# Two-layer transformer kernel: the seam between the second attention and the last mixture of experts is interleaved with both

## The edit

The first batch's division, output projection, normalisation, transposition, split and first choice of experts are put between the last 18 granules of attention; the second batch's are put in passes 0 and 1. DVE gets for pass 0, between its low parts, the choice for group 1, `denominators(1, 1)`, `divided(1, 2)`, `divided(1, 3)`, residual and statistics of groups 2 and 3 and `inverse_roots(1)`; for passes 1 and 2 the choices for groups 2 and 3. ACT standardises the second batch at the end of pass 0 and copies its turned groups in pass 1. Root and reciprocal of the variance are replaced by integer arithmetic and three Newton steps on DVE. The weights are split by POOL after the maxima of units 13 and 14. The bias of the output projection is one matmul of 512 columns instead of one of 128 for each tile. The second layer's projections come in another order, and the first loads for attention wait for 6 split tiles instead of 7. Buffers that are not alive together share room, which makes place for this.

In the diff the first `first_batch` is TensorE's, called after each granule, the second is VectorE's, run after its last maximum, and the last hunk is GpSimd's, after the maxima of unit `v`.

```diff
-                for g in range(G + 1):
-                    if g < G:
-                        seq += [(g, x) for x in ("a", "b", "q", "v")]
-                    if g:
-                        seq += [(g - 1, x) for x in ("k", "s")]
+                for g in range(0, G, 2):
+                    seq += [(g, "a"), (g, "b"), (g, "q"), (g, "v"), (g + 1, "a"), (g + 1, "b"), (g, "k"), (g, "s")]
+                    seq += [(g + 1, "q"), (g + 1, "v"), (g + 1, "k"), (g + 1, "s")]
-        half_parts = [[2 * G // 2, 2 * G], [7, 3 * G]]
+        half_parts = [[2 * G // 2, 2 * G], [3 * G // 2, 3 * G]]
...
+            def first_batch(left):
+                if left == 18:
+                    spread(0)
+                if left == 17:
+                    spread(1)
+                if left == 14:
+                    out_product(0)
+                if left == 13:
+                    out_product(1)
+                if left == 5:
+                    turn_tokens(0)
+                if left == 4:
+                    turn_tokens(1)
+                if left == 1:
+                    logits(0)
+            def out_product(g):
+                pe.wait_ge(s["norm_done1"], 2 if g == 1 else g + 1)
+                b, bank = g // 2, out_bank[g]
+                mm(PS[:, bank, :], ONES[0:1, :], BOG[0:1, b, :].unsqueeze(1).broadcast_to([1, GT, P]), start=True, stop=False)
+                for t in range(GT):
+                    at = 512 * g + P * t
+                    last = mm(PS[:, bank, P * t:P * t + P], hT[:, at:at + P], WOG[:, 1, b, :], start=False, stop=t == GT - 1)
...
-            pe.wait_ge(s["g_split"], 1)
+            pe.wait_ge(s["g_split"], 2 * E1)
-            logits(0)
+            up(0, 0)
             logits(1)
-            up(0, 0)
             for x in range(X1):
                 up(x, 1)
+                if x == 1:
+                    turn_tokens(2)
                 down(x, 0)
-                if x + 2 < X1:
+                if x == 1:
+                    turn_tokens(3)
+                if 2 <= x < X1 - 2:
                     logits(x + 2)
                 up(x, 2)
+                if x == 0:
+                    spread(2)
+                    spread(3)
+                if x == 1:
+                    logits(2)
                 down(x, 1)
...
                 up(x, 3)
+                if x == 0:
+                    out_product(2)
                 down(x, 2)
+                if x == 0:
+                    out_product(3)
+                if x == 1:
+                    logits(3)
...
+            def first_batch():
+                denominators(1, 0)
+                divided(1, 0)
+                divided(1, 1)
+                for g in range(2):
+                    residual(1, g)
+                    statistics(LNG, g)
+                inverse_roots(0)
+                for g in range(2):
+                    for t in range(GT * g, GT * g + GT):
+                        last = V.tensor_scalar(XH[:, t, :], X[:, t, :], ST4[:, t:t + 1], ST1[:, t:t + 1], ALU.subtract, ALU.mult)
+                    last.then_inc(s["ln_xhat"], 1)
+                for g in range(2):
+                    dve.wait_ge(s["g_hT"], g + 1)
+                    V.tensor_scalar(hT[:, group(g)], PS[:, turned_bank[g], :], MODC[:, 1, 3, 0:1], MODC[:, 1, 2, 0:1], ALU.mult, ALU.add)\
+                        .then_inc(s["g_hT_copied"], 1)
+                    if g == 0:
+                        dve.wait_ge(s["g_hT_copied"], 1)
+                        link(V.tensor_copy(CTH[:, group(0)], hT[:, group(0)]))
+                        V.tensor_tensor(CTL[:, group(0)], hT[:, group(0)], CTH[:, group(0)].bitcast(F32), ALU.subtract).then_inc(s["g_start"], 1)
...
+                    if l == 1 and v == U - 3:
+                        for r in range(RING):
+                            pool.wait_ge(s[f"qk_in_{r}1"], 16 * 15 * (U // RING))
+                        for e in range(E1):
+                            Q.tensor_copy(W1H[:, e, :], W1[:, e, :]).then_inc(s["g_high"], 1)
+                        for e in range(E1):
+                            Q.tensor_copy(W2H[:, e, :, :], W2[:, e, :, :]).then_inc(s["g_high"], 1)
+                        for e in range(2):
+                            weights_low(e)
+                    if l == 1 and v == U - 2:
+                        for e in range(2, 2 * E1):
+                            weights_low(e)
```

More of the change, by code:

```diff
@@ L37 @@
 F32R = mybir.dt.float32r
+I32 = mybir.dt.int32
 BF16 = mybir.dt.bfloat16
@@ L140, in build @@
         GW3 = sb("GW3", [P, T])
+        over = ExitStack()
+        LT = over.enter_context(nc.sbuf_tensor("LT", [L + 1, T * P], F32))
+        WEG = over.enter_context(nc.sbuf_tensor("WEG", [P, B, E0, D], F32))
+        over.close()
+        CTH, CTL = (sb(n, [P, T * P], F32R) for n in ("CTH", "CTL"))
         keep = ExitStack()
@@ L170, in build @@
         DR = att("DR", [P, B, P])
+        FIN = att("FIN", [P, GT, D])
+        CMP, CEQ = (att(n, [P, GT, E1, E1]) for n in ("CMP", "CEQ"))
+        SELE, SELL = (att(n, [P, GT, E1]) for n in ("SELE", "SELL"))
         PBF = PB[:, :, :, :].rearrange("p a b c -> p (a b c)")
@@ L202, in build, with logits_bank @@
         YS = HF[:, 1024:2048].rearrange("p (r n) -> p r n", r=2)
-        CWB = sb("CWB", [P, 2, E1, 512])
-        FIN = sb("FIN", [P, GT, D])
+        XN = HF[:, 0:1024].rearrange("p (t d) -> p t d", t=TB)
+        CWB = PBF.rearrange("p (x e n) -> p x e n", x=2, e=E1)
         CWD = nc.dram_tensor("chosen", (2, E1, 512), F32).ap()
-        CMP, CEQ = (sb(n, [P, GT, E1, E1]) for n in ("CMP", "CEQ"))
-        SELE, SELL = (sb(n, [P, GT, E1]) for n in ("SELE", "SELL"))
+        spread_bank, out_bank, turned_bank = (4, 5, 1, 0), (7, 4, 1, 0), (5, 4, 1, 0)
+        def logits_bank(x):
+            return {0: 7, 2: 1}.get(x, 0)
         names = """small_loaded later_loaded experts_loaded weights_transposed weights_copied
@@ L586, in attention @@
                                 values(u - 1, TB - 1)
+                        if l == 1:
+                            first_batch(U * ng - u * ng - g)
                 values(U - 1, TB - 1)
                 pe.wait_ge(s[f"exp_done{l}"], U * ng)
-                for b in range(B):
+                for b in range(B if l == 0 else 0):
                     pe.wait_ge(s[f"dc_ready{l}"], b + 1)
@@ L593, in attention, with spread @@
                            start=True, stop=True).then_inc(s[f"rb_psum{l}"], 1)
+            def spread(g):
+                b, e = g // 2, g % 2
+                pe.wait_ge(s["dc_ready1"], b + 1)
+                if g == 0:
+                    pe.wait_ge(s["mx_reduced1"], U * len(sched[1][1]))
+                    pe.wait_ge(s["nm_copied1"], U)
+                if g == 3:
+                    pe.wait_ge(s["g_tanh_in"], 2)
+                mm(PS[:, spread_bank[g], :], CST[:, C_BLK:C_BLK + P], DCM[:, 0, 4 * e:4 * e + 4, :].rearrange("p c n -> p (c n)"),
+                   start=True, stop=True).then_inc(s["rb_psum1"], 1)
@@ new lines, in out_product @@
+            def out_product(g):
[5 more added lines that the diff above has]
+                    last = mm(PS[:, bank, P * t:P * t + P], hT[:, at:at + P], WOG[:, 1, b, :], start=False, stop=t == GT - 1)
+                last.then_inc(s["o_psum1"], 1)
@@ new lines, in turn_tokens, with logits @@
+            def turn_tokens(g):
+                pe.wait_ge(s["ln_xhat"], G * SCALED.index(LNG) + g + 1)
+                pe.wait_ge(s["o_added1"], (1, 2, 3, 4)[g])
+                for t in range(GT * g, GT * g + GT):
+                    src = XH[:, t, :] if t < TB else XN[:, t - TB, :]
+                    last = tr(PS[:, turned_bank[g], P * (t % GT):P * (t % GT) + P], src, IDF)
+                last.then_inc(s["g_hT"], 1)
+            def logits(x):
+                if x < G:
+                    pe.wait_ge(s["g_start"], x + 1)
+                else:
+                    pe.wait_ge(s["g_cur"], x - G + 1)
+                if x >= 2:
+                    pe.wait_ge(s["g_tanh_in"], x)
+                o = PS[:, logits_bank(x), 0:E1 * GT]
+                for t in range(GT):
+                    at = 512 * (x % G) + P * t
+                    last = mm(o[:, E1 * t:E1 * t + E1], hT[:, at:at + P], WG1[:, x // G, :], start=True, stop=True)
+                last.then_inc(s["g_lg"], 1)
@@ L755, in _ @@
                     pe.wait_ge(s["wog_ready"], 1)
[L756 to L769, removed]
+                    for g in range(G):
+                        pe.wait_ge(s["norm_done0"], g + 1)
+                        if g >= 2:
+                            pe.wait_ge(s["o_added0"], g - 1)
+                        b = g * GT // TB
+                        for t in range(GT):
+                            at = 512 * g + P * t
+                            last = mm(PS[:, 4 + g % 2, P * t:P * t + P], hT[:, at:at + P], WOG[:, 0, b, :], start=True, stop=True)
+                        last.then_inc(s["o_psum0"], 1)
                     heads()
```

(131 more changed lines are left out.)

51 lines of the change are left out of this document (31 added, 20 removed).

## The computation

```python
h = layernorm(x) * (1 + ca) + sa
x = x + ga * attention1(h)              # 16 heads of 8, softmax over 1024 keys, then @ Wo.T + bo
h = layernorm(x) * (1 + cb) + sb
x = x + gb * more_forward(h)

def more_forward(cur):                  # cur: 2048 tokens x 128
    for r in range(4):
        logits = cur @ Wg[r] + bg[r]
        vals, idx = top_k(logits, 2)
        w = softmax(vals)               # cw[n, e]: w where expert e is chosen, else 0
        hmid = gelu(einsum('nh,ehf->enf', cur, W1) + b1[:, None, :])   # 4 experts, 128 -> 512
        y = einsum('enf,efh->enh', hmid, W2) + b2[:, None, :]
        cur = cur + einsum('ne,enh->nh', cw, y)
    return cur
```

## The kernel as it stood

| | before |
|---|---|
| time, median of 3 runs | 1462.6 us (1459.69 to 1464.34) |
| the profiled execution's own time | 1463.09 us |
| its span | 1461.2 us |
| mean granted clock of TensorE | 0.927 |
| busy: PE / DVE / ACT / POOL | 1167.1 / 1125.1 / 871.8 / 248.9 us |
| chain that ended last | PE 65%, DVE 21%, issue 7%, ACT 4% |

### Profiler output for the unedited kernel

The page is one execution under the profiler, slowest core; times in us unless marked ns, Lnnn a source line. Parts: engine busy times, 40 slices in busy tenths (PEclk is TensorE's granted clock), DMA queues, the critical chain, the costliest instruction groups (busy, mean ns, idle before and its releaser), DMA issues.

```text
span 1461.2 us, 20440 instructions
## 1 busy us (share of the span) xinstructions
PE 1167.1 (80%) x6802; PEld 615.7 (42%) x6802; DVE 1125.1 (77%) x2331; ACT 871.8 (60%) x1333; POOL 248.9 (17%) x316
## 2 busy tenths in 40 slices
PE   1748888887689886647777777778789999999998
PEld 1412222223367752201111111111467777878786
DVE  6777787783889868788888888882468777777786
ACT  3316666664412233506777777778358787878786
POOL 8130000000000110300000000000033333323222
PEclk9959999999689988858999999999579999999999
DMA  6011111100000000011011010100012212121120
GB/s 192 5 42 30 31 36 38 30 20 5 0 1 0 1 0 0 13 29 23 18 28 23 22 27 18 30 4 7 0 30 59 59 30 59 34 55 36 53 60 28
DMA packets 69411, 42.87 MB, mean 29 GB/s; under 512 B 49432, under 2 KB 58460, under 8 KB 67132
## 3 DMA queue, kind: packets, MB, share of 16 engines
q1 hardware_dynamic: 69308, 41.56, 11.7%
HBM read 23.76 MB, written 1.18 MB: 17 GB/s over the span
## 4 chain that ended last, share of the span: by engine, by line
PE 65%; DVE 21%; issue 7%; ACT 4%; SPq 1%; DMA 1%; POOL 1%; DVEq 0%; ACTq 0%; POOLq 0%
PE PS L560 14%; PE PS L526 11%; DVE NMA L1245 8%; PE PS L778 8%; PE PS L780 7%; PE PS L779 7%; PE PS L640 4%; PE PS L541 3%; DVE X L1364 2%; PE PS L632 1%; DVE PROD L1320 1%; PE PS L807 1%; ACT PB L913 1%; PE PS L764 1%; DVE HX L1242 1%
## 5 line engine op out<-in xcount | busy, mean ns | idle before, releaser
L913 ACT ACTIVATE PB<-PS 128x1024 f32<-128x1024 f32 (+1 forms) x448 | 415.5, 933 | 179.4 <-PE PS L541 111.5
L526 PE MATMUL PS<-KT,QT 64*128 64x512 bf16 (+3 forms) x896 | 175.5, 383 | 171.4 <-DVE NMA L1245 114.5
L1245 DVE TENSOR_REDUCE NMA<-PS 128x1 f32<-128x512 f32 x384 | 247.5, 686 | 60.0 <-PE PS L526 57.2
L1581 DVE TENSOR_TENSOR HML<-XH,HMH 128x512 fp32r<-128x512 f32 x256 | 196.0, 779 | 79.0 <-ACT HMH L1108 74.9
L560 PE MATMUL PS<-PB,VA 128*32 128x512 f32 (+3 forms) x1792 | 253.1, 563 | 0.9 <-ACT PB L913 0.5
L526 PEld LDWEIGHTS PS<-KT,QT 64*128 64x128 bf16 x896 | 50.6, 93 | 424.9 <-DVE NMA L1245 198.0
L1105 ACT ACTIVATE XH<-PS,B 128x512 f32<-128x512 f32 x256 | 186.1, 727 | 26.7 <-PE PS L780 26.6
L1108 ACT ACTIVATE HMH<-PS,B 128x512 fp32r<-128x512 f32 x256 | 187.6, 733 | 0.0
L1245 DVE TENSOR_REDUCE NMB<-PS 128x1 f32<-128x512 f32 x256 | 165.0, 686 | 10.8 <-PE PS L526 10.7
L541 PE MATMUL PS<-QT,KT 64*128 64x512 bf16 (+3 forms) x896 | 165.0, 359 | 4.2 <-ACT PB L913 3.7
L1748 POOL TENSOR_TENSOR hT<-hT,HX 128x512 f32<-128x512 f32 x64 | 95.0, 1485 | 262.5 <-DVE HX L1590 262.4
(11 more groups left out here) (239 smaller groups left out, 1608.8 us busy)
## 6 DMA issues: line engine op xcount, KB each, us to landing
CWB<-chosen SPq DMA_DIRECT2D x16, 1024.0 KB, 5.2
KT<-KP SPq DMA_DIRECT2D x192, 32.0 KB, 2.0
QT<-QP SPq DMA_DIRECT2D x192, 32.0 KB, 2.0
hT<-OT SPq DMA_DIRECT2D x64, 32.0 KB
X<-in_L_attn_x SPq DMA_DIRECT2D x2, 512.0 KB, 5.3
CSV<-in_rope SPq DMA_DIRECT2D x1, 1024.0 KB, 4.8
W<-in_L_ffn_W SPq DMA_DIRECT2D x1, 1024.0 KB, 6.4
W<-in_L_ffn_W SPq DMA_DIRECT2D x4, 256.0 KB, 6.7
```

Of the source, the lines that this page charges most:

```text
L526: mm(PS[:, banks[a], 0:w], QT[64 * a:64 * a + 64, r, P * i:P * i + P], KT[64 * a:64 * a + 64, r, 512 * c:512 * c + w], start=True, stop=Tr ...
L913: A(PB[:, 2 * (j % 2) + half, :, q0:512], PS[:, 2 * (n % 2):2 * (n % 2) + 2, q0:512], ACT.Exp, scale=scale)\
L1245: V.tensor_reduce(dst[:, v % 2, a, i:i + 1], PS[:, bank, 0:w], AX.X, ALU.max).then_inc(s[f"mx_reduced{l}"], 1)
L1581: V.tensor_tensor(HML[:, at, :], HMF[:, f, :], HMH[:, at, :].bitcast(F32), ALU.subtract).then_inc(s["g_lo"], 1)
```

## Expected

The prediction took the seam as time without overlap and pass 0 as becoming DVE's. Its terms, 1462.6 - 48.9 - 5 - 2 + 5.5 + 10, gave 1422.2 us; it forecast 1423, 1410 to 1440 in 8 of 10 cases.

## On the chip

The kernel now needs 1.6% less time.

| | before | changed |
|---|---|---|
| time, median of 4 runs | 1462.13 us | 1438.87 us (1435.59 to 1444.61) |
| ratio, 95% interval | | 0.984 (0.9821 to 0.9859) |
| the profiled execution's own time / its span | 1463.09 / 1461.2 us | 1444.61 / 1442.3 us |
| granted clock | 0.927 | 0.939 |

The changed kernel is 1.6% faster, by 23.3 us, where 39.6 us were forecast. The profiled execution is the slowest of its four, 5.7 us above their median.

A forecast was written before the change was run, and what follows sets the result against it.

The forecast's parts named there:

- The seam: Between attention's last value product and the first expert product: about 48.9 us without overlap, which the change moves away.
- Attention's tail: Last 18 of attention's exponentials: inserted PE spreads, output products, turns and logits take 7 us, 5.5 counted as delay.
- The experts' start: First expert product to first GELU, 8 us before: chooser wait and table load stay, slow clock goes, 5 us off.
- The projections' new order: Ahead of the second attention: first loads start one tile earlier, so 2 of DVE's 3.10 us idle go.
- Passes 0 to 2: Expert passes taking the second batch: some 11 us more DVE work makes pass 0 DVE's, PE gets 6; 10 us added.
- way to end slower: Attention and passes 0 to 2: inserted products wait for DVE's chain, some 60 us return, about 1470 us; slower 0.02.

## Afterwards

### Why the prediction was near in its sum and wrong in one term

The kernel was forecast at 1423 us and took 1438.87, near the upper end of the range of 1410 to 1440. The gain was 23.3 us where the sum gave 40.4.

The main cause of the gain is that the first batch's finishing (division, output projection, normalisation, transposition, split and first choice of experts) no longer lies between attention and the experts but between attention's last granules. With PE's pieces of it put back behind attention, and all else as changed, the kernel took 1456.74 us: 17.9 of the 23.3 us by the medians, 15.6 by the ratios, hang on where those pieces stand.

**The seam: right.** The forecast took 48.9 us between attention's last value product and the first expert product as what goes. From start to start it was 49.90 us and became 0.99, 48.91 less. That the two agree to the last digit is luck: the forecast's figure is 1.0 us short of its own two marks, and it left out the 0.99 us that stay.

**Attention's tail: right.** Seven inserted pieces were priced at 7 us of PE work, 5.5 of it as delay. From attention's first maximum to its last value product PE was busy 7.5 us more (287.8 to 295.3) and the way grew by 5.31 us; with the pieces taken out it was 5.58 shorter again.

**The experts' start: right in size, wrong in its reason.** 5 us were taken off the way from the first product to the first GELU, because the slow clock would be gone, while the wait for the chooser would stay. The way went from 8.11 to 3.69 us, 4.42 less, but by the chooser: ACT used to handle the choices of passes 0 and 1, 3.02 us apart, ahead of its first GELU, and now only that of pass 0, which comes 1.40 us sooner behind the first product. That the size agrees is luck.

**The projections' new order: open.** 2 us were forecast. DVE's idle 3.10 us before its first maximum of the second attention is gone, and that maximum started 1.24 us earlier; but over six profiles of kernels that all have the new order it started anywhere from 616.49 to 621.91 us, so one trace doesn't size it.

**Passes 0 to 2: the step that failed.** The forecast added 10 us for the work put in: some 11 us for DVE, which was to make pass 0 DVE's, and 6 us for PE; waits stood in it at nothing, except in the way to end slower. From the first GELU to the first weighted sum of pass 2 it was 29.31 us more (60.66 before, 89.97 after). DVE's work was sized well: from the first product to that sum it was busy 62.27 us instead of 50.26. But pass 0 didn't become DVE's, which was busy for only 66% of those 93.66 us. PE was busy 12.8 us more and stood 12.1 us more (16.25 instead of 4.16), 24.9 together. A pass is a ring, from an up product over GELU and a low part to a down product, with few buffers between; PE takes its instructions in order, so a piece set into it stops the ring for as long as its own input is late. Three things make up the excess:

- *The second batch's pieces.* With them left out of the passes, the way from the first expert product to the first weighted sum of pass 2 fell from 93.66 to 78.22 us; it had been 68.77 before the change. PE was busy 11.2 us less and stood 4.2 us less. By their own length the pieces are about 7.6 us: in attention's tail two spreads (the matmuls that lay out the denominators) took 2.1, two output products 4.3 and two turns 1.2. The rest of the 11.2 isn't taken apart; PE's products that ran at the lower clock are in it.
- *Waits for small steps, and the clock behind them.* PE stood 2.34 us for DVE's reciprocals of the denominators, 2.70 for a split by GpSimd, and 4.53 for the distances, a step of DVE in the choice of experts, a wait that only guarded a PSUM bank; behind the last two the granted clock was 0.79 and 0.65, a mixture of its two levels, 1.2 and 2.4 GHz. The Trainium skill, "TensorE: Matmul & The Clock Gate", in the part on HAM oscillation, tells of waits for DMA between bursts of matmuls that let the gate fall back, so that each next burst starts slow. The trace agrees in this, here with waits for other engines. With the last two of these waits and the one of the next point taken away, and all work kept, the clock of that way rose from 0.89 to 0.96 and it fell from 93.66 to 82.65 us, although a wait of 2.26 us for another step of DVE came up.
- *The round trip of the first choice.* It goes by DMA through DRAM, and took 21.2 us from the first store (1029.19) to the first weighted sum (1050.40), of which the load at its end took 8.9. In the kernel before, 17.6 us passed between the same two (1071.10 to 1088.72), 5.2 of them in the load, and DVE waited only 0.22 for it; now it waited 9.56. The second batch's division stands behind that sum in DVE's order, so PE, which had work until 1048.65, stood 5.42 us for it, at a granted clock of 0.66 from 1050.40 to 1060.00. With this wait alone taken away both waits went, and the trace got 6.5 us shorter, the median 2.1: it was a loss, but not the main one.

The three overlap: 15.4 us without the second batch's pieces and 11.0 without three waits add to 26.4, more than the stretch's excess of 24.9. How the 24.9 divide among them stays open, and so does why the two edits gained less in the times (10.4 and 7.0 us by the ratios) than in the one trace of each; the changed kernel's profiled execution was the slowest of its four, 5.7 us above their median.

**The other side.** The forecast's way to end slower was that inserted products wait for DVE's chain and hold up both attention and the passes. In attention it hardly happened; in passes 0 to 2 it did, with 12.1 us more in which PE stood, a quarter of the seam's worth.

### What to carry to other kernels

Even work that is hidden in a stage whose bound is another engine can cost nearly its own length, as in attention's tail, where pieces that kept PE busy 7.5 us more cost 5.3. Work that is set into a tight ring of three engines costs its length and each wait of its input, and PE's clock after that: look, piece by piece, when its input is ready against when the ring comes to it, and put the piece behind the next product where it isn't. (That last step was tried here for one piece only, together with two other edits; what it is worth alone isn't shown.) And when a stage is started earlier, look for the latencies that its old start had hidden, such as a choice that goes through DRAM and back: the engine that waits for it holds up all that stands behind in its order.

### What the runs showed of the hardware that was not expected

The four stores of one choice (2112 packets, most of 4 bytes) kept the DMA engines busy until about 1032.2; yet the load that waits for them was issued 12.2 us behind the first store (1029.19 to 1041.35), and 12.3 us in the kernel before (1071.10 to 1083.44). The slices below cover 1029 to 1042 us of the changed kernel, 0.325 us each; the lone 3 near the end is an instruction fetch.

```profile
DMA  0004362734000000000000000000000000003000
```

Most of the latency is thus not transfer. The Trainium skill, "DMA: Bandwidth & Descriptors", in the part on the anatomy of one DMA, which is written for transfers issued by GpSimd, says that the semaphore fires only when the last byte is confirmed at its target, and that this "can cause a surprisingly long delay especially when the write target is HBM". These stores were issued by SyncE. The trace agrees with the direction; it doesn't show what the time is spent on.

The split of the expert weights on GpSimd (casts of 128x512 in 0.57 us each, four in 2.28; differences in 1.25) ran beside DVE's maxima without a trace: those took 685 ns on the mean, 686 before.
